# Starting a gated feed-forward on half of the tokens, and doubling the residual slots of an output projection

### What is the reference?

```python
# first attention (its layernorm, softmaxes and rms norm are left out)
y = y / rms * rms_weight
x = x + y.reshape(B, T, C) @ Wout.T
...
def _layer(x, wqkv, qs, ksc, wo, lg, lb, w1, b1, w2, b2):   # called twice
    ...                                  # local attention gives o: [b, n, 512]
    x = x + o @ wo                       # 512 -> 1024
    h = shift_token(x)                   # upper 512 features move on by one token
    mu, var = h.mean(-1), h.var(-1)
    h = (h - mu) / sqrt(var + 1e-5) * lg + lb
    a, g = split(h @ w1 + b1, 2)         # 1024 -> 2 * 2730
    h = a * gelu(g)
    return x + h @ w2 + b2               # 2730 -> 1024
```

### Which lines change?

In each layer of the last block only windows 0 and 1 are projected and normalised ahead of the feed-forward; windows 2 and 3 are projected in pieces of two feature tiles behind the steps 2 to 9 of the first half, in two banks of psB, and their mean, centring, squares, variance, inverse, product and affine step are spread over the steps up to 19. The first half takes four hidden chunks on window 0 before it takes the same four on window 1. WO1 has moved into the second matmul's weight tile (W2R, chunks 12 to 15), so four W1 chunks are loaded ahead and twelve W2 chunks instead of sixteen. Squares, centring and affine come in two halves each. In the output projection of the first attention there are eight residual slots, two of them loaded during the attention, and semaphores count slots in pairs.

```diff
+def w1_steps(h):
+    first = 4 if h == 0 else 0
+    out = [(hc, tc) for tc in range(2) for hc in range(first)]
+    return out + [(hc, tc) for hc in range(first, 22) for tc in range(2)]
...
+def wo1_bank(k, w, ft):
+    return k.psA[:, ft % 4, :] if w < 2 else k.psB[:, ft % 2, :]
...
 def pe_w1(k, s, wt, l, h):
...
+    for q, (hc, tc) in enumerate(w1_steps(h)):
...
+        mm.then_inc(s.gu, 1)
+        if h == 0:
+            if q == 0:
+                pe_var1(k, s, l, 1)
+            elif 2 <= q < 10:
+                pe_wo1(k, s, l, 2 + (q - 2) // 4, 2 * ((q - 2) % 4), 2 * ((q - 2) % 4) + 2)
+            if q == 7:
+                pe_mean1(k, s, l, 2)
+            elif q == 10:
+                pe_mean1(k, s, l, 3)
+            elif q == 11:
+                pe_var1(k, s, l, 2)
+            elif q == 15:
+                pe_var1(k, s, l, 3)
...
 def pe_mlp(k, s, wt, l):
...
-    pe_wo1(k, s, l, 0)
-    pe_wo1(k, s, l, 1)
+    pe_wo1(k, s, l, 0, 0, 8)
     pe_mean1(k, s, l, 0)
-    pe_wo1(k, s, l, 2)
-    pe_mean1(k, s, l, 1)
-    pe_wo1(k, s, l, 3)
-    pe_mean1(k, s, l, 2)
-    pe_var1(k, s, l, 0)
-    pe_mean1(k, s, l, 3)
-    for w in range(1, 4):
-        pe_var1(k, s, l, w)
+    pe_wo1(k, s, l, 1, 0, 8)
+    pe_var1(k, s, l, 0)
+    pe_mean1(k, s, l, 1)
...
+def act_late1(k, s, l, q):
+    if q == 0:
+        act_ivar1(k, s, l, 1)
+        act_aff1(k, s, l, 1, 0)
+    elif q == 1:
+        act_aff1(k, s, l, 1, 1)
+    elif q in (9, 10):
+        act_sq1(k, s, l, 2, q - 9)
+    elif q == 12:
+        act_ivar1(k, s, l, 2)
+    elif q in (13, 14):
+        act_sq1(k, s, l, 3, q - 13)
+    elif q == 15:
+        act_aff1(k, s, l, 2, 0)
+    elif q == 16:
+        act_ivar1(k, s, l, 3)
+        act_aff1(k, s, l, 2, 1)
+    elif q in (18, 19):
+        act_aff1(k, s, l, 3, q - 18)
...
+def dve_late1(k, s, l, q):
+    if q == 0:
+        dve_norm1(k, s, l, 1)
+    elif 2 <= q < 10:
+        dve_add1(k, s, l, 2 + (q - 2) // 4, 2 * ((q - 2) % 4), 2 * ((q - 2) % 4) + 2)
+    if q in (7, 8):
+        dve_cent1(k, s, l, 2, q - 7)
+    elif q in (11, 12):
+        dve_cent1(k, s, l, 3, q - 11)
+    elif q == 13:
+        dve_norm1(k, s, l, 2)
+    elif q == 17:
+        dve_norm1(k, s, l, 3)
...
-def sp_wo_load(k):
-    k.sy.wait_ge(k.s_att.sc, len(steps0()))
-    for j in range(4):
-        k.sy.dma_start(out=k.XWO[:, j, :], in_=k.xr[:, j, :]).then_inc(k.ld4[j], 16)
+def xwo(k, j):
+    s = j % 8
+    if s < 2:
+        return k.QPF[:, 4 * s:4 * s + 4, 512:768]
+    if s < 6:
+        return k.XWO[:, s - 2, :].rearrange("p (a b) -> p a b", a=4)
+    return k.QPF[:, 4 * s - 24:4 * s - 20, 768:1024]
+def sp_wo_load(k, j):
+    if j == 0:
+        k.sy.wait_ge(k.s_att.ms, 12)
+    elif j == 2:
+        k.sy.wait_ge(k.s_att.sc, len(steps0()))
+    elif j == 6:
+        k.sy.wait_ge(k.s_att.ms, 16)
+    elif j >= 8:
+        k.sy.wait_ge(k.st[j // 2 % 4], 32)
+    k.sy.dma_start(out=xwo(k, j), in_=k.xr[:, j, :].rearrange("p (a b) -> p a b", a=4)).then_inc(k.ld4[j // 2 % 4], 16)
...
 def sp_wo(k, s):
...
-        if 2 <= j < NT - 2:
-            sy.wait_ge(k.st[(j + 2) % 4], 16 * ((j + 2) // 4))
-            sy.dma_start(out=k.XWO[:, (j + 2) % 4, :], in_=k.xr[:, j + 2, :]).then_inc(k.ld4[(j + 2) % 4], 16)
-        if j == 5:
+        if j == 0:
+            sp_wo_load(k, 6)
+            sp_wo_load(k, 7)
+        if j >= 3 and j % 2 and j < 10:
+            sp_wo_load(k, j + 5)
+            sp_wo_load(k, j + 6)
+        if j == 4:
             sp_y0(k, k.s_att, 3)
```

More of the change, by code:

```diff
@@ L455, in sp_q @@
                 sp_y0(k, s, c - 1)
+                if c == 3:
+                    sp_wo_load(k, 0)
+                    sp_wo_load(k, 1)
         sp_qload(k, q, n + 3)
@@ L949, in dve_wo @@
         k.ve.wait_ge(s.mm, j + 1)
-        k.ve.wait_ge(k.ld4[j % 4], 16 * (j // 4 + 1))
+        k.ve.wait_ge(k.ld4[j // 2 % 4], 32 * (j // 8 + 1))
         for oc in range(2):
-            x = k.XWO[:, j % 4, 512 * oc:512 * oc + 512]
-            add = k.ve.tensor_tensor(x, x, k.psA[:, 2 * (j % 2) + oc, :], op=ALU.add)
+            x = xwo(k, j)[:, 2 * oc:2 * oc + 2, :]
+            add = k.ve.tensor_tensor(x, x, k.psA[:, 2 * (j % 2) + oc, :].rearrange("p (a b) -> p a b", a=2), op=ALU.add)
         add.then_inc(s.add, 1)
@@ L962, in dve_wo @@
         k.qm += 1
-def sp_wo_load(k):
-    k.sy.wait_ge(k.s_att.sc, len(steps0()))
-    for j in range(4):
-        k.sy.dma_start(out=k.XWO[:, j, :], in_=k.xr[:, j, :]).then_inc(k.ld4[j], 16)
+def xwo(k, j):
[15 more added lines that the diff above has]
+    k.sy.dma_start(out=xwo(k, j), in_=k.xr[:, j, :].rearrange("p (a b) -> p a b", a=4)).then_inc(k.ld4[j // 2 % 4], 16)
 def sp_wo(k, s):
     sy = k.sy
+    for j in range(2, 6):
+        sp_wo_load(k, j)
     for j in range(NT):
         sy.wait_ge(s.add, j + 1)
-        sy.dma_start(out=k.x1r[:, j, :], in_=k.XWO[:, j % 4, :]).then_inc(k.st[j % 4], 16)
-        if 2 <= j < NT - 2:
-            sy.wait_ge(k.st[(j + 2) % 4], 16 * ((j + 2) // 4))
-            sy.dma_start(out=k.XWO[:, (j + 2) % 4, :], in_=k.xr[:, j + 2, :]).then_inc(k.ld4[(j + 2) % 4], 16)
-        if j == 5:
+        sy.dma_start(out=k.x1r[:, j, :].rearrange("p (a b) -> p a b", a=4), in_=xwo(k, j)).then_inc(k.st[j // 2 % 4], 16)
+        if j == 0:
[5 more added lines that the diff above has]
+        if j == 4:
             sp_y0(k, k.s_att, 3)
         n = quants(NS0) + (j - 6) // 3
-        if j in (6, 9, 12):
-            if n + 3 < NQ:
-                sp_qload(k, k.q, n + 3)
+        if j == 6:
+            sp_qload(k, k.q, NQ - 1)
+        if j >= 6 and j % 3 == 0 and n < NQ:
             sp_qturn(k, k.q, n)
             sp_qstore(k, k.q, n - 1)
-    sp_qturn(k, k.q, NQ - 1)
-    sp_qstore(k, k.q, NQ - 2)
     sp_qstore(k, k.q, NQ - 1)
@@ L991, in sp_wo @@
     for b in range(4):
-        sy.wait_ge(k.st[b], 16 * 4)
+        sy.wait_ge(k.st[b], 64)
 OCS = (512, 512, 512, 512, 512, 256)
@@ L1489, in pool_weights, with pool_wo1 @@
         g.dma_start(out=k.WQKV[:, :, 512 * c:512 * c + 512], in_=w[:, :, 512 * c:512 * c + 512]).then_inc(s.wq[c], 16)
-    g.dma_start(out=k.WO1, in_=k.h["wo1"][l].rearrange("(a p) o -> p a o", p=128)).then_inc(s.wo, 16)
-    for n in (44 * l, 44 * l + 1):
+    for n in range(44 * l, 44 * l + 4):
         pool_w1(k, s, n)
+def pool_wo1(k, s, l):
+    k.ge.dma_start(out=k.WO1, in_=k.h["wo1"][l].rearrange("(a p) o -> p a o", p=128)).then_inc(s.wo, 16)
 def pool_w2(k, s, l, c):
@@ L1504, in pool_w1, with w1_done @@
     k.ge.dma_start(out=out, in_=src).then_inc(s.w1[n % 4], 16)
+def w1_steps(h):
+    first = 4 if h == 0 else 0
+    out = [(hc, tc) for tc in range(2) for hc in range(first)]
+    return out + [(hc, tc) for hc in range(first, 22) for tc in range(2)]
+def w1_done(n):
+    l, h, hc = n // 44, n // 22 % 2, n % 22
+    return 88 * l + 44 * h + w1_steps(h).index((hc, 1)) + 1
 def pool_mlp(k, s, m, l):
     g = k.ge
[L1509 to L1513, removed]
+    for n in range(44 * l + 4, 44 * l + 44):
+        if 12 <= n % 44 < 17:
+            if n % 44 == 12:
+                g.wait_ge(m.wm, 32 * (l + 1))
                 g.wait_ge(m.xh, 4 * l + 4)
-                pool_w2(k, s, l, slice(16, 22))
-            g.wait_ge(m.gu, 2 * n - 6)
+            c = 12 + 2 * (n % 44 - 12)
+            pool_w2(k, s, l, slice(c, c + 2))
+        g.wait_ge(m.gu, w1_done(n - 4))
         pool_w1(k, s, n)
@@ L1521, in pool_mlp @@
         g.wait_ge(m.dm, 32)
-        pool_w2(k, s, 1, slice(0, 16))
+        pool_wo1(k, s, 1)
+        pool_w2(k, s, 1, slice(0, 12))
 def sp_cols(k, s, l):
@@ L1752, in sp_loc, with pe_wo1 @@
                                      in_=k.QK[:, t4, 512 * w:512 * w + 512]).then_inc(k.yt[w], 16)
-def pe_wo1(k, s, l, w):
+def wo1_bank(k, w, ft):
+    return k.psA[:, ft % 4, :] if w < 2 else k.psB[:, ft % 2, :]
+def pe_wo1(k, s, l, w, f0, f1):
     t = k.te
-    t.wait_ge(k.yt[w], 64 * (l + 1))
-    for ft in range(8):
+    if f0 == 0:
+        t.wait_ge(k.yt[w], 64 * (l + 1))
+        if w == 2:
+            t.wait_ge(s.iv, 4 * l + 2)
+    for ft in range(f0, f1):
         n = 32 * l + 8 * w + ft
         if n >= 4:
-            t.wait_ge(s.xa, n - 3)
+            t.wait_ge(s.xa, n - 3 if w < 2 else n - 1)
         for t4 in range(4):
-            mm = t.matmul(k.psA[:, n % 4, :], k.WO1[:, t4, 128 * ft:128 * ft + 128],
+            mm = t.matmul(wo1_bank(k, w, ft), k.WO1[:, t4, 128 * ft:128 * ft + 128],
                           yt1(k, w)[:, t4, :], start=(t4 == 0), stop=(t4 == 3))
@@ L1777, in pe_var1 @@
 def pe_var1(k, s, l, w):
-    k.te.wait_ge(s.sq, 4 * l + w + 1)
+    k.te.wait_ge(s.dd, 2 * (4 * l + w) + 2)
     for ft in range(8):
+        if ft % 4 == 0:
+            k.te.wait_ge(s.sq, 2 * (4 * l + w) + ft // 4 + 1)
         mm = k.te.matmul(k.psB[:, w, :], k.ONESD[:], k.SQX[:, ft, :], start=(ft == 0), stop=(ft == 7))
@@ L1785, in pe_w1 @@
     t = k.te
[L1786 to L1800, removed]
+    for q, (hc, tc) in enumerate(w1_steps(h)):
```

(89 more changed lines are left out.)

### What did one profiled run look like?

How to read it: one execution, slowest core, us unless ns; L and a number is a source line. 1 busy time by engine, 2 the same in 40 slices (tenths; PEclk the granted TensorE clock), 3 DMA queues, 4 the chain that set the end, 5 groups by cost and what they waited for, 6 DMA issues and landing times.

```text
span 3027.4 us, 46618 instructions; the slowest of 8 cores (3016.0 to 3027.4 us)
## 1 busy us (share of the span) xinstructions
PE 2620.3 (87%) x17064; PEld 1287.2 (43%) x17064; DVE 1655.1 (55%) x1934; ACT 1428.0 (47%) x1822; POOL 355.0 (12%) x234
## 2 busy tenths in 40 slices
PE   3977777777769979988999878999999886999998
PEld 2434444444423434444544533444444442444444
DVE  7868998899966873785347262212216544221223
ACT  5689899999911212221358844101106865110110
POOL 0001223223231230221100000000000000000000
PEclk8988877888889999999999888999999898999999
DMA  7331348667688553444831114413443013431434
GB/s 191 59 80 44 78 112 171 151 141 172 146 222 240 152 117 101 122 73 78 151 54 20 24 21 70 73 28 53 69 70 57 12 19 55 76 55 22 77 89 158
DMA packets 325037, 280.21 MB, mean 93 GB/s; under 512 B 261584, under 2 KB 270032, under 8 KB 322256
## 3 DMA queue, kind: packets, MB, share of 16 engines
q1 hardware_dynamic: 289952, 180.74, 24.6%
q0 software_dynamic: 34864, 96.48, 17.2%
HBM read 252.39 MB, written 42.47 MB: 97 GB/s over the span
## 4 chain that ended last, share of the span: by engine, by line
PE 54%; ACT 13%; DVE 12%; DVEq 10%; issue 5%; DMA 3%; SPq 2%; ACTq 1%; POOL 0%; POOLq 0%
PE psA L1798 19%; PE psB L1819 10%; ACT ARENA L790 4%; PE psA L1561 3%; PE psA L1100 3%; ACT ARENA L1712 3%; DVEq L355 2%; DVEq L391 2%; PE psA L1765 2%; PE psA L1574 2%; PE psA L572 2%; DVEq L1233 1%; DVE QBUF L1228 1%; DVE QBUF L1234 1%; PE psB L1100 1%
## 5 line engine op out<-in xcount | busy, mean ns | idle before, releaser
L1798 PE MATMUL psA<-QBUF,ARENA 128*128 128x512 bf16 x2752 | 600.1, 381 | 20.6 <-DVE ARENA L1947 20.3
L790 ACT ACTIVATE ARENA<-psA 128x1024 bf16<-128x1024 f32 x544 | 530.8, 1037 | 46.4 <-PE psA L717 18.0
L1798 PEld LDWEIGHTS psA<-QBUF,ARENA 128*128 128x128 bf16 x2752 | 270.1, 98 | 350.7 <-issue 30.4
L1891 ACT ACTIVATE ARENA<-psA,B1GC 128x512 bf16<-128x512 f32 x168 | 115.2, 687 | 612.0 <-PE psA L1798 612.0
L1947 DVE SCALAR_TENSOR_TENSOR ARENA<-psA,B1AC,ARENA 128x512 bf16<-128x512 f32 (+1 forms) x176 | 131.9, 750 | 477.0 <-ACT ARENA L1891 468.3
L706 PE MATMUL psA<-ARENA 64*128 64x512 bf16 x896 | 204.0, 445 | 132.4 <-ACT ARENA L790 121.5
L1819 PE MATMUL psB<-ARENA 128*128 128x512 bf16 x1408 | 306.3, 379 | 0.0
L750 PE MATMUL psB<-ARENA 128*128 128x65 bf16 x4352 | 259.2, 209 | 14.0 <-DVE ARENA L817 13.3
L750 PEld LDWEIGHTS psB<-ARENA 128*128 128x128 bf16 x4352 | 202.0, 107 | 129.2 <-issue 123.9
L421 POOL TENSOR_TENSOR ARENA<-ARENA,QBUF 128x2048 bf16<-128x2048 bf16 (+1 forms) x42 | 151.4, 3606 | 593.2 <-DVE ARENA L392 593.2
L1819 PEld LDWEIGHTS psB<-ARENA 128*128 128x128 bf16 x1408 | 137.3, 98 | 163.6
(11 more groups left out here) (304 smaller groups left out, 3888.0 us busy)
## 6 DMA issues: line engine op xcount, KB each, us to landing
ARENA<-w POOLq DMA_DIRECT2D x84, 512.0 KB, 6.2
ARENA<-x_in SPq DMA_DIRECT2D x32, 512.0 KB, 8.9
x_s<-ARENA SPq DMA_DIRECT2D x32, 512.0 KB, 3.4
ARENA<-x_s SPq DMA_DIRECT2D x32, 512.0 KB, 4.9
QBUF<-wg SPq DMA_DIRECT2D x22, 512.0 KB, 5.5
QBUF<-wu SPq DMA_DIRECT2D x22, 512.0 KB, 5.1
ARENA<-wqgT_s POOLq DMA_DIRECT2D x10, 1024.0 KB, 6.6
ARENA<-wquT_s POOLq DMA_DIRECT2D x10, 1024.0 KB, 9.3
```

Source lines behind the costliest of these rows:

```text
L790: e.activation(k.U0[:, i % 4, :, :], k.psA[:, b:b + 2, :], AF.Exp).then_inc(s.ex, 1)
L1798: mm = t.matmul(k.psA[:, 2 * (st % 2) + ag, :], k.W1S[:, n % 4, ag, ic, :], k.XH[:, ic, c:c + 512], start=(ic == 0), stop=(ic == 7))
L1891: e.activation(k.GH[:, st % 2, :], k.psA[:, 2 * (st % 2) + 1, :], AF.Gelu, bias=k.B1GC[:, hc:hc + 1]).then_inc(s.ge, 1)
```

### How long did it take before?

| | before |
|---|---|
| median of 3 runs (lowest to highest), us | 3028.06 (3025.18 to 3028.39) |
| profiled execution, us; its span on core 4, us | 3028.96; 3027.4 |
| TensorE matmul busy | 2620.3 us (87%) |
| VectorE busy | 1655.1 us (55%) |
| ScalarE busy | 1428.0 us (47%) |
| the chain that ended last, by engine | PE 54%, ACT 13%, DVE 12%, DVEq 10%, issue 5%, DMA 3% |
| granted TensorE clock, mean by core | 0.928 to 0.937 |

### What did the forecast say?

Where the change acts, TensorE was taken to wait for a serial chain of other engines or for transfers. Gains of 34 us (layers) and 12 us (output projection) sum to 46 us, giving 2982 us, range 2966 to 3002.

### What happened to the run time?

Change in run time: -1.4%.

The changed kernel took 2989.28 and 2989.95 us; its ratio to the kernel before (four executions, 3025.18 to 3050.69 us) is 0.9864 (95% interval 0.9837 to 0.9892), so it is about 41 us faster (33 to 49 by the interval; the medians, 3028.2 and 2989.6, lie 38.6 us apart).

What follows compares the result with a forecast made beforehand.

Steps and rivals of the forecast that it cites:

- Both terms: The two gains summed in the forecast: about 34 us in the two feed-forward layers and 12 us in the output projection.
- 32 us were forecast: Feed-forward: time until the first step, of which 15.7 us for two windows' projection, the rest for window 0's normalisation chain.
- The layers: 34 us forecast: Feed-forward, first projection matmul to third step of the first weight: 67 us after the change, gains of 19 and 15 us.
- 30 us of matmuls: Feed-forward, after the first step begins: 136 matmuls (64 projection, 40 statistics, 32 of two steps) take 30.2 us.
- The last term: Feed-forward: six more table loads per layer, with the affine halves, overrun two steps, put at 5 us.
- its rate of 61.02 us for 275 matmuls: Feed-forward: measured matmul rate used to price 224 matmuls at 49.7 us before and 136 at 30.2 us after.
- Six more table loads per layer: Feed-forward, ScalarE: going between Gelu and the inverse deviation adds six table loads per layer at 1.28 us.
- The rival: Feed-forward: ScalarE's late work delays each Gelu of the first twenty steps over 2.5 us, giving 3035 us; chance of slower 0.03.
- The output projection: 12 us forecast: Output projection: of TensorE's 29.0 us waiting for VectorE's adds 12 us go, as transfer engines are already 0.89 busy.
- the first wait of 11.6 us: Output projection: eight slots with two preloaded remove this first wait, with loads issued five tiles ahead instead of two.

### Why was the prediction right?

The forecast was 2982 us (2966 to 3002), 46 us faster; measured were 2989 us, about 41 us faster. The direction, the places and the order of their sizes held. Both terms were a few microseconds too large, and one of the layers came out at its forecast by errors that offset each other.

**The main cause.** Some 70% of the gain (29.4 of 41.2 us by the stretches) come from hiding windows 2 and 3 of each layer's projection and layernorm under the steps of the first weight. With this overlap alone the kernel took 0.9898 of the time before (about 30 us less), and the stretches of the two layers fell from 228.5 and 227.2 to 214.2 and 212.3 us; with everything but the overlap they stayed at 228.5 and 226.5 us. The mechanism is the one that was forecast: work of ScalarE and VectorE for which TensorE stood idle is now done beside its steps. Before, TensorE (layer 1, core 4) waited 3.4, 5.1 and 6.8 us for the squares of windows 1 to 3, and 10.5 us ahead of the third step, where the first Gelu stood behind 11.4 us of affine of windows 2 and 3: 25.8 us in all. Now it waits 8.2 us for the chain of window 0 ahead of the first step, and 2.8 and 2.4 us later. The first step starts 31.7 us after the first projection matmul (layer 2: 33.0), where 32 us were forecast.

**The layers: 34 us forecast, 29.4 measured.** The forecast compared the time up to the third step: 85.8 and 82.4 us before, and for the kernel after 32 us to the first step, 30 us of matmuls and 5 us for ScalarE's late work overrunning two steps. The last term was too small. From the first step to the second weight a layer has 792 matmuls, 171.1 us at the 0.216 us of full speed (3.45 us for the 16 of a step); core 4 took 182.2 us in layer 1 and 178.6 us in layer 2, so the surplus was 11.1 and 7.5 us. In layer 1 it holds waits of 2.8 and 2.4 us for the Gelu chain, 2.5 us more for the first step (6.0 us), 1.4 us more for the fourth (4.9 us) and about 1 us more for the twentieth, behind the second wait. The granted clock shows the slow steps. Kernel after, core 4, layer 1, and below it two rows of the kernel before, at the third steps of its two layers; window, length, busy us of PE, PEld, DVE, ACT and POOL, then PE clock, DMA share, GB/s:

```profile
1758.82:1767.06 8.24, 0.01 (x1) 0.04 (x2) 6.54 (x3) 6.00 (x9) 0.00 (x0) 0.69 0.00 1
1767.06:1771.50 4.44, 4.44 (x11) 1.61 (x12) 0.00 (x0) 3.34 (x2) 0.00 (x0) 0.50 0.00 0
...
1786.37:1789.80 3.43, 3.43 (x10) 1.29 (x11) 0.95 (x2) 2.38 (x4) 0.00 (x0) 0.58 0.00 0
...
1864.60:1866.68 2.08, 1.86 (x4) 0.70 (x6) 2.08 (x2) 0.00 (x0) 0.00 (x0) 0.50 0.00 0
```

```profile
1839.30:1843.30 4.00, 4.00 (x12) 1.52 (x13) 0.51 (x1) 0.00 (x0) 0.00 (x0) 0.61 0.63 126
...
2551.47:2555.47 4.00, 4.00 (x10) 1.48 (x11) 0.51 (x1) 0.00 (x0) 0.00 (x0) 0.50 0.63 126
```

After 8.24 us without matmuls the clock was at its lower level (0.50 of 2.4 GHz is 1.2 GHz) for the first 4.4 us of the first step, and after the wait of 2.82 us it was 0.58 over the fourth. The Trainium skill ("TensorE: Matmul & The Clock Gate", part 1) states the levels of 1.2 and 2.4 GHz and that idle time returns the engine to the lower; the granted clock of 0.50 behind the idle stretch agrees.

The kernel before had such a slow step too, its third, behind the last wait: past the start of that step it took 1.6 us (layer 1) and 2.2 us (layer 2) more than its 656 matmuls need. The forecast left that out of the gain, and its rate of 61.02 us for 275 matmuls holds that slow start, which made its 30 us of matmuls 0.8 us too long. So the sum for core 4 is, in layer 1, 85.8 + 1.6 - (31.7 + 29.4 + 11.1) = 15.2 us (stretches 229.1 and 213.8), where 19 were forecast, and in layer 2, 82.4 + 2.2 - (33.0 + 29.4 + 7.5) = 14.7 us (226.3 and 211.6), where 15 were forecast. That layer 2 met its forecast was in part luck: its surplus was 7.5 us and not 5.

**What the overrun is made of.** Six more table loads per layer, as forecast. With Ln and Exp of windows 1 to 3 replaced by a function that needs no load, the layers fell from 214.1 and 212.2 to 206.4 and 206.8 us, so the loads, with the slow steps behind the waits that they make, cost 7.7 and 5.4 us of the overlap's gain. One load took 1.28 us. The Trainium skill ("ScalarE: Activation LUTs", "What ACT_TABLE_LOAD costs") states 1283 ns for the load, which the trace bears out, and 2.66 us for a switch with its drain. Here the trace differs: from the end of the Gelu at 1775.26 us to the start of Ln at 1776.58 are 1.32 us, so the measured switch costs the load alone.

**The rival** that all late work on ScalarE would eat the gain did not come: behind the first step TensorE waited over 0.4 us for other engines only in the two places above, and on the fifth to eighth steps ScalarE itself waited 4.49 us each for TensorE. Its price of 3035 us does not follow from its own terms: with the 34 us eaten and the 12 us of the output projection kept it would have been 3016 us.

**The output projection: 12 us forecast, 9.2 measured.** That the first wait of 11.6 us would go was right, and a part of the 29 us of waits was kept as forecast, 21.9 us on core 4. Two things were not foreseen. One is a new wait: the forecast looked at what the loads of residuals wait for, not at what else stands in the same queue. The last load of down weights was issued at 886.6 us, behind slot loads that waited for stores to land and behind 10.3 us of turning attention output, and VectorE, in order, held tile 9's add for 15.4 us. With that one load issued three tiles earlier (one trace) TensorE's longest wait fell from 14.1 to 4.5 us and the stretch on cores 4 to 7 from 83.0 to 76.0 us. The other is the clock: of the 12.4 us that core 4 gained here, 7.1 were waits and 5.6 shorter matmul time (65.5 to 59.9 us busy), with the granted clock at 0.88 instead of 0.84; the forecast counted waits alone. That the size came out near 12 is thus partly luck.

**Left open.** How much of the output projection's gain comes from the two slots loaded during attention and how much from the longer lead was not separated, nor whether the load of the transfer engines (share 0.89 before, 1.04 after) keeps the waits that are left. With the slots and without the overlap the time itself was not told from that of before (0.9983, 0.9937 to 1.0028); their gain is read from the stretches, which differed by up to 3 us between two executions of the same program part. The 1.5 us in the first feed-forward, and the differences under 1 us elsewhere, are not explained.

### What carries over to other kernels?

When a stage is a serial chain over tiles on several engines, count how often the matrix engine pays the chain; starting the next dense stage on the first tiles and feeding the others in between its steps leaves one payment. Price the fed-in work by the engine that it shares with the dense stage, step by step: here ScalarE had up to 4.5 us free per step, and only the two steps with table changes beside an affine overran, while the step with table changes alone (the thirteenth) did not. That suggests, though no run here placed it so, to put work that changes tables into steps without other late work, or into a form that needs no change. More buffers move the limit to the next one in the same in-order queue: look at what stands behind the loads that are now issued earlier.

### What did the runs show of the hardware that was not expected?

- A switch of ScalarE's function table cost 1.28 us with no further gap over 0.02 us: Gelu, load, Ln start at 1774.57, 1775.28 and 1776.58 us.
- Squares and affines behind a Gelu (1824.90 us) needed no load, and neither did Exp behind Ln, so only Ln after Gelu and Gelu after Exp paid here.
- The same wait of 2.8 us ahead of the fourth step was followed by a step at a clock of 0.58 (4.9 us) in layer 1 and by one at full speed (3.6 us) in layer 2 of core 4. Over the eight cores and two layers it went with the first step: in ten cases the first step took 5.9 to 6.2 us and the fourth 4.8 to 5.0, in six the first took 4.9 and the fourth ran at full speed. With the wait gone (no table changes) the fourth ran at full speed behind a first step of 5.9 to 6.2 us in all sixteen.
